# State-space layer with taps from PSUM and transposes inside its loop; cosine attention's norm, K and Q by blocks inside the experts

**Trace summary.** The page is one execution under the profiler, slowest core; times in us unless marked ns, Lnnn a source line. Parts: engine busy times, 40 slices in busy tenths (PEclk is TensorE's granted clock), DMA queues, the critical chain, the costliest instruction groups (busy, mean ns, idle before and its releaser), DMA issues.

```text
span 1514.5 us, 18325 instructions
## 1 busy us (share of the span) xinstructions
PE 1292.5 (85%) x6733; PEld 695.4 (46%) x6733; DVE 1236.0 (82%) x2291; ACT 1003.0 (66%) x1228; POOL 687.2 (45%) x266
## 2 busy tenths in 40 slices
PE   5888997888899979999799877777777789977996
PEld 4445665778577647776445411111211122222443
DVE  6865667898533485678888799999999999999898
ACT  2073336666433334443655599999999999999995
POOL 0002630000000000000600089999999999999996
PEclk9997999999899999999999899999999999999997
DMA  9500000000000000000000252322222232220000
GB/s 379 202 15 0 1 1 29 2 2 1 1 1 1 1 1 0 1 1 1 0 1 1 53 195 84 111 103 93 111 111 85 110 111 97 99 111 1 0 1 28
DMA packets 19792, 81.22 MB, mean 54 GB/s; under 512 B 5371, under 2 KB 9347, under 8 KB 10627
## 3 DMA queue, kind: packets, MB, share of 16 engines
q1 hardware_dynamic: 18838, 73.76, 13.4%
q10 hardware_dynamic: 864, 6.29, 1.0%
HBM read 76.47 MB, written 1.47 MB: 51 GB/s over the span
## 4 chain that ended last, share of the span: by engine, by line
issue 50%; DVE 24%; PE 20%; ACT 4%; DMA 1%; POOL 1%; DVEq 0%; POOLq 0%; ACTq 0%
DVE mask L2118 16%; PE ps L824 4%; PE ps L1128 4%; PE ps L739 2%; PE ps L635 1%; PE ps L1117 1%; DVE arena L1596 1%; PE ps L742 1%; PE ps L1035 1%; DMA arena<-in_adjT 1%; PE ps L747 1%; PE ps L734 1%; DVE mask L1542 1%; PE ps L700 1%; PE ps L1102 1%
## 5 line engine op out<-in xcount | busy, mean ns | idle before, releaser
L2118 DVE SCALAR_TENSOR_TENSOR mask<-ps,w_Wt,mask 128x1024 f32<-128x1024 f32 x426 | 508.1, 1271 | 1.5 <-PE ps L1022 1.5
L1430 ACT ACTIVATE ps<-ps,wstep 128x1024 f32<-128x1024 f32 x486 | 495.6, 1107 | 11.2 <-PE ps L1022 8.1
L1022 PE MATMUL ps<-arena,seld 96*128 96x512 bf16 x972 | 291.1, 385 | 77.2 <-ACT ps L1430 73.2
L545 POOL TENSOR_SCALAR arena<-arena,w_Wt 128x2048 f32<-128x2048 f32 x50 | 271.6, 5433 | 4.9
L508 POOL PARTITION_ALL_REDUCE arena<-arena x2 | 0.7, 372 | 516.0 <-DVE arena L1703 516.0
L824 PE MATMUL ps<-arena,xn 128*128 128x195 bf16 (+1 forms) x768 | 184.8, 275 | 30.2 <-DVE XT L1760 22.5
L1022 PEld LDWEIGHTS ps<-arena,seld 96*128 96x128 bf16 x972 | 64.9, 98 | 275.5 <-ACT ps L1430 249.1
L1022 PE MATMUL ps<-arena,selx 96*128 96x512 bf16 x544 | 163.6, 384 | 30.1 <-DVE mask L2118 27.1
L1326 ACT ACTIVATE xn<-arena 128x1024 bf16<-128x1024 f32 (+1 forms) x128 | 118.6, 933 | 59.0 <-PE ps L824 58.8
L824 PE MATMUL ps<-arena,XT 128*128 128x195 bf16 (+1 forms) x640 | 154.6, 283 | 0.0
L539 POOL TENSOR_TENSOR arena<-arena,mask 128x2048 f32<-128x2048 f32 x25 | 113.2, 4527 | 3.7
(11 more groups left out here) (412 smaller groups left out, 2358.2 us busy)
## 6 DMA issues: line engine op xcount, KB each, us to landing
mask<-dif_dram SPq DMA_DIRECT2D x25, 1024.0 KB, 4.6
xn<-dif_dram SPq DMA_DIRECT2D x13, 1024.0 KB, 4.5
arena<-dif_dram SPq DMA_DIRECT2D x13, 1024.0 KB, 4.7
arena<-in_adjT SPq DMA_DIRECT2D x10, 1024.0 KB, 8.3
arena<-in_adjT ACTq DMA_DIRECT2D x6, 1024.0 KB, 14.1
arena<-arena SPq DMA_DIRECT2D x12, 128.0 KB, 2.6
x<-in_x SPq DMA_DIRECT2D x1, 1024.0 KB, 7.6
w_w1e<-in_w1e SPq DMA_DIRECT2D x1, 1024.0 KB
```

Source lines behind the costliest of these rows:

```text
L545: pool.tensor_scalar(pool_max, pool_max, W["Wt"][:, 3, D - KP + k + 1:D - KP + k + 2], None, ALU.max).then_inc(pool_step_d, 1)
L1022: m = mm(ps[:, bank + b, :], sel.broadcast_to([3 * GF, P]), xg[:, g, c * BLK:(c + 1) * BLK], start=start, stop=True, skip_group_check=True)
L1430: A(state, state, ACT.Relu, bias=wstep[:, f, d + 1:d + 2]).then_inc(chain_act, 1)
L2118: V.scalar_tensor_tensor(dst, src, w, dst, ALU.add, ALU.max).then_inc(max_step, 1)
```

**Starting point.**

| what | before |
|---|---|
| median of 3 runs | 1515.55 us |
| profiled execution, its own time | 1516.2 us |
| its span | 1514.5 us |
| mean granted TensorE clock, share of full speed | 0.972 |
| TensorE matmul busy | 1292.5 us (85%) |
| VectorE busy | 1236.0 us (82%) |
| ScalarE busy | 1003.0 us (66%) |
| VectorE operation on 128x1024 out of PSUM (L2118), mean | 1271 ns |
| VectorE's masked add in the experts (L1930) | 36.1 us busy, 70.2 us idle before it, on TensorE |
| its start in three units running | 505.15, 508.65, 512.15 us |
| VectorE's mask in the attention loop (L2034) | 44.0 us busy, 39.6 us idle before it, on ScalarE |
| 16 norm transposes (L602) ahead of the attention | 2.89 us |
| one K product of a tile (L915) | 0.39 us, the next begins 0.22 us later |
| two up matmuls of 512 columns (L847) | 1.88 us |

**Computes.**

```python
x = x + L0_gnn(norm(x), adj)
x = x + mamba2(norm(x))                  # changed
x = x + L1_gnn(norm(x), adj)             # attention, 2 heads
x = x + experts(norm(x))                 # 8 experts, top 2; takes work in
x = x + cosine_attention(norm(x), adj)   # changed
x = x + L2_ffn(norm(x)); x = x + L3_gnn(norm(x), adj); x = x + L3_ffn(norm(x))

# mamba2
z, xBC, dt = split(x @ W_in)                       # 256, 384, 4 columns
xBC = silu(conv_b + sum(xp[k:k+L] * conv_w[:, k] for k in range(4)))
xh, B, C = split(xBC)                              # 256, 64, 64
dt = softplus(dt + dt_bias); dA = dt * -exp(A_log); A_cum = cumsum(dA) per chunk of 128
Y = diagonal part of each chunk + C @ state * exp(A_cum) + xh * D
Y = rmsnorm(Y * silu(z)) ; out = Y @ W_out @ W_lin + b_lin

# cosine_attention
Qn = cos_normalize(f @ Wq.T); Kn = cos_normalize(f @ Wk.T)
att = softmax(where(adj > 0, Kn @ Qn.T, NEG)); out = 0.5 * att @ f + 0.5 * f
```

**Modification.** In the state-space layer the raw copies go: VectorE reads the taps straight from the PSUM banks, in halves of 1024 columns, the two halves interleaved. The z products are made two tiles to a bank, beside the taps, and gated in one ScalarE operation each. The channel transposes of tiles 0 and 1 stay ahead of the loop; those of the other tiles run in the loop, two chunks ahead. Warm-up matmuls in a chunk go from 6 to 2, and the matmul of the new state comes after the warm-up. The 40 and 14 warm-up matmuls ahead of the loop become 10. GpSimd's first two row inputs wait only for the cumulative sums. The output bias is added to x ahead of the taps.

For the cosine attention, the norm, K, Q, the lengths (now by Newton steps on VectorE alone) and the transposes of K are cut into four blocks; those of blocks 0 to 2 run between the units of the next block of experts (the key transposes of block 2 in the attention loop), and block 3 in the first 14 steps of the attention loop.

```diff
-                    for k in range(KC - 1):
-                        i = V.scalar_tensor_tensor(conv[m], raw[:, u % 2, k:k + N], W["convw"][:, m, k:k + 1], conv[m],
-                                                   ALU.mult, ALU.add)
+                    raw = ps[:, 4 * (u % 2):4 * (u % 2) + 4, :].rearrange("p b n -> p (b n)")
+                    for h, k in taps:
+                        back = KC - 1 - k
+                        lo, hi = max(h * HALF_N, back), (h + 1) * HALF_N
+                        if k == 0:
+                            dve.wait_ge(raw_read, u * NB + 2 * h + 2)
+                        else:
+                            dve.wait_ge(dve_step, tapped[u, h, k - 1])
+                        i = V.scalar_tensor_tensor(conv[m][:, lo:hi], raw[:, lo - back:hi - back], W["convw"][:, m, k:k + 1],
+                                                   conv[m][:, lo:hi], ALU.mult, ALU.add)
...
-                        A(raw[:, u % 2, KC - 1 + b * BLK:KC - 1 + (b + 1) * BLK], ps[:, 4 * (u % 2) + b, :], ACT.Copy)
...
-        WARM = 6
+        WARM = 2
+        HALF_N = N // 2
+        TAPS = ((0, 0), (0, 1), (1, 0), (0, 2), (1, 1), (1, 2))
...
+                pe.wait_ge(conv_done, 3)
+                gated(0)
+                pe.wait_ge(conv_done, 4)
+                for g in range(1, RZ):
+                    gated(g)
                 pe.wait_ge(dA_ready, 1)
...
+                for g in range(RZ, T // 2):
+                    gated(g)
                 pe.wait_ge(acum_ready, 1)
+                keep_busy(7, 10)
...
+                pe.wait_ge(conv_done, 6)
+                channels(0)
+                channels(1)
...
                 for c in range(T):
                     if c + 1 < T:
                         rows(c + 1)
-
-                    pe.wait_ge(xdt_ready, c + 1)
-                    if c >= 2:
-                        pe.wait_ge(h_ready, c - 1)
-                    mm(ps[0:DST, 6 + c % 2, 0:DIN], xs[:, c, DIN:XB], xdd[:, c % 2, :], start=True, stop=True).then_inc(s_ps, 1)
+                    if c + 2 < T:
+                        channels(c + 2)
...
+                    pe.wait_ge(xdt_ready, c + 1)
                     pe.wait_ge(M_ready, c + 1)
+                    mm(ps[0:DST, 6 + c % 2, 0:DIN], xs[:, c, DIN:XB], xdd[:, c % 2, :],
+                       start=True, stop=True, skip_group_check=True).then_inc(s_ps, 1)
...
                 for u in range(len(units)):
+                    b, e = units[u]
+                    if b >= 2 and e == 2:
+                        pe.wait_ge(QT_ready, b - 1)
+                        key_rows(b - 2)
+                    if b and e == 4:
+                        if b >= 2:
+                            pe.wait_ge(KnT_ready, b - 1)
+                        cosine_transposes(b - 1)
+                    if b and e == 5:
+                        pe.wait_ge(o1_read, b * (E1 + 1) + 1)
+                        keys_queries(b - 1)
+                    if b and e == 7:
+                        query_rows(b - 1)
...
             def cosine():
-                keep_busy(0, 18)
-                norm_transposes(4)
...
+                    if n == 2:
+                        key_rows(2)
+                    if n == 3:
+                        cosine_transposes(3)
+                    if n == 5:
+                        keys_queries(3)
+                        query_rows(3)
+                    if n == 13:
+                        key_rows(3)
...
+                    if b and e == 0:
+                        block_root(b - 1)
+                    if b and e == 1:
+                        block_newton(b - 1, 2)
+                    if b and e == 2:
+                        block_newton(b - 1, 1)
+                        block_norm(b - 1)
+                    if b and e == 3:
+                        attended(b - 1)
+                    if b and e == 5:
+                        squares(b - 1, 0)
+                        squares(b - 1, 1)
+                    if b and e == 6:
+                        lengths_newton(b - 1, 3, first=True)
+                        lengths(b - 1)
+                    if b and e == 7:
+                        keys(b - 1)
...
+                    if n == 0:
+                        block_newton(NB - 1, 2)
+                    if n == 1:
+                        block_newton(NB - 1, 1)
+                        block_norm(NB - 1)
+                    if n == 3:
+                        attended(NB - 1)
+                    if n in (6, 7):
+                        squares(NB - 1, n - 6)
+                    if n == 8:
+                        lengths_newton(NB - 1, 1, first=True)
+                    if n == 9:
+                        lengths_newton(NB - 1, 2)
+                        lengths(NB - 1)
+                    if n == 11:
+                        keys(NB - 1)
```

More of the change, by code:

```diff
@@ L172, in build @@
         MAMBA_END = at[0]
-        raw = lay(2, KC - 1 + N, to=XS_END)
-        conv_x = [lay(N, to=ROWIN_AT), lay(N, to=MAMBA_END)]
+        conv_x = [lay(N, to=XS_END - N), lay(N, to=MAMBA_END)]
         conv = conv_x + [conv_bc]
         CONV_ORDER = (2, 0, 1)
-        RZ = 5
-        WARM = 6
+        RZ = 3
+        WARM = 2
+        HALF_N = N // 2
+        TAPS = ((0, 0), (0, 1), (1, 0), (0, 2), (1, 1), (1, 2))
+        Z_BESIDE = 5
         yT = lay(3, 2, P, to=0)
@@ L282, in build @@
         RC = 4
-        cmp = lay(RC, N, dt=BF16)
         onesb = lay(2, dt=BF16)
@@ L287, in build @@
         sw = lay(T)
-        hT2 = lay(2, H2 // P, BLK, to=T * D)
-        y2 = lay(NB, TB, D)
+        assert at[0] <= KN_AT
+        cmp = lay(RC, N, dt=BF16, to=KT_AT)
+        hT2 = lay(2, H2 // P, BLK, to=KN_AT)
+        y2 = lay(NB, TB, D, fresh=True)
         LOOP_COMPARES = {(0, 12): (0, 1), (0, 13): (2, 3), (1, 12): (4,), (1, 13): (5,), (1, 14): (6,), (1, 15): (7,),
@@ L293, in build @@
                        (2, 14): (8,), (2, 15): (9,)}
-        XN_DVE = [11 * q for q in range(6)] + [55 + T, 66 + T]
-        XN_ACT = [5 * q for q in range(6)] + [25, 30]
-        ROOTS = [q + 1 for q in range(5)] + [5, 6, 7]
+        XN_DVE = [11 * q for q in range(5)] + [44 + T, 44 + 2 * T, 55 + 2 * T]
+        XN_ACT = [5 * q for q in range(5)] + [20, 20, 25]
+        ROOTS = [q + 1 for q in range(4)] + [4, 4, 5, 6]
         cmp_ready = sem("cmp_ready"); cmp_used = sem("cmp_used")
@@ L473, in _ @@
             pool.wait_ge(x_ready, 1)
[L474 to L479, removed]
+            pool.memset(Hst[:, 0, :], 0.0).then_inc(consts, 1)
+            pool.wait_ge(acum_ready, 1)
             def rowin_of(c):
@@ L689, in mamba, with gated @@
-                keep_busy(4, 40)
+                def gated(g):
+                    if g >= RZ:
+                        pe.wait_ge(z_read, g - RZ + 1)
+                    for k in range(2):
+                        i = mm(ps[:, 4 + g % RZ, k * DIN:(k + 1) * DIN], tok(2 * g + k), W["win"][:, 0:DIN],
+                               start=True, stop=True, skip_group_check=True)
+                    i.then_inc(z_ps, 1)
+                pe.wait_ge(conv_done, 3)
+                gated(0)
+                pe.wait_ge(conv_done, 4)
@@ L690, in mamba @@
+                for g in range(1, RZ):
+                    gated(g)
                 pe.wait_ge(dA_ready, 1)
-                pe.wait_ge(raw_read, 3 * NB)
                 dA = small[:, 1, :]
[L693 to L710, removed]
@@ L711, in mamba, with channels @@
-                pe.wait_ge(acum_ready, 1)
+                mm(ps[:, 7, 0:T * NH], upper[:], dA, start=True, stop=True, skip_group_check=True)
+                mm(ps[:, 7, T * NH:2 * T * NH], ones[:], dA, start=True, stop=True, skip_group_check=True).then_inc(front_ps, 1)
+                for g in range(RZ, T // 2):
+                    gated(g)
+                pe.wait_ge(acum_ready, 1)
+                keep_busy(7, 10)
+                def channels(e):
+                    if e >= 2:
+                        pe.wait_ge(xs_ready, e - 1)
+                    pe.wait_ge(silu_done, 3 if e < T // 2 else 4)
+                    for k in range(2):
+                        tr(ps[:, 2 + e % 2, k * P:(k + 1) * P], conv_x[k][:, e * P:(e + 1) * P], ident[:])
+                    tr(ps[:, 2 + e % 2, DIN:XB], BT[:, e * P:(e + 1) * P], ident[0:DST, 0:DST]).then_inc(xs_ps, 1)
@@ L829, in _, with cosine_transposes, keys_queries, query_rows @@
             attention(A1, 2, W["WVu"], D + 4)
+            def cosine_transposes(b):
+                for t in range(b * TB, (b + 1) * TB):
+                    pe.wait_ge(xn_ready, XN_DVE[4] + t + 1)
+                    i = tr(ps[:, FRONT_BANKS[b][0], t % TB * P:(t % TB + 1) * P], xn[:, t, :], ident[:])
+                i.then_inc(xnT_ps, 1)
+            def keys_queries(b):
+                pe.wait_ge(xnT_ready, NB * 4 + b + 1)
+                for pair in range(2):
+                    bank = FRONT_BANKS[b][1 - pair]
+                    for k in range(2):
+                        t = b * TB + 2 * pair + k
```

(163 more changed lines are left out.)

80 lines of the change are left out of this document (33 added, 47 removed).

**After the run.** New time over old: 0.9729, so faster.

The changed kernel takes 1477.11 us (median of 4 runs, 1475.08 to 1479.9) against 1517.93 us of the kernel before beside it; the ratio is 0.9729, 95% interval 0.9697 to 0.9762. The prediction was 1481.5 us, range 1470 to 1496. One of the five runs of the cosine part alone, the profiled one, was disturbed and took 1672.39 us, so no row of it is used and its ratio goes by the other four.

A forecast was written before the change was run, and what follows sets the result against it. VectorE's taps were taken to bound the state-space front from 92.06 us, TensorE the state-space loop, experts and attention loop. 1515.55 - 20 - 2 - 12 = 1481.5 us, range 1470 to 1496.

The forecast's parts named there:

- three gains: State-space front 20 us, state-space loop 2 us and cosine attention net 12 us, all taken off 1515.55 us.
- The way to the state-space loop: Ahead of the state-space loop: z products beside taps, earlier row inputs, 14 transposes moved; start near 122 us, 20 us gained.
- The loop: State-space loop: TensorE full at 4.44 us a chunk, expected to fall to 4.3 us; 2 us gained.
- second bound: State-space loop: VectorE gains a 0.45 us copy and then has nearly 4 us of work itself.
- The cosine hand-over: Experts' end to first masked score: nearly all of 37 us goes; after costs in experts and attention, net 12 us gained.
- Work paid in the experts: Experts, full on TensorE: moved transposes, K, Q and query rows cost about 4.1 us a block, 12 us for three.
- Stalls in the experts from VectorE's bursts: Experts: VectorE's squares, 4.6 us a block against 2.4 us idle a unit, should cost 6 us in stalls.
- Start of the attention loop: Cosine attention: starting its loop should cost 2 us.
- The fourth block in the attention loop: Cosine attention loop: the last block adds 5 us, on TensorE.
- The way to slower: State-space loop: TensorE waits on VectorE, half clock, sixteen chunks over 7 us, stalled experts, about 1535 us; slower 0.03.

**Why the prediction was right, and which of its terms missed.**

**Outcome.** The kernel became 2.7% faster, 1517.93 to 1477.11 us (ratio 0.9729, 0.9697 to 0.9762), inside the forecast of 1470 to 1496. The main cause is work of TensorE that left the critical path or the program in the state-space layer: that part of the change alone took 1492.46 us (ratio 0.9817), two thirds of the gain. The cosine part alone took 1501.67 to 1507.49 us (0.9913), the other third, and the two add up to the whole. The total lies near the forecast partly by luck: the forecast's three gains (20, 2 and 12 us) were 10 us too low together, 44.3 us in the traces, and 4.8 us that it did not foresee were lost in stretches that were not changed.

**The way to the state-space loop: right.** The forecast had the loop start near 122 us in place of 142; the first state matmul came at 120.74. The forecast gave the gain to z products beside the taps, early row inputs and transposes moved into the loop. With the z products put back behind the taps, they stood on the chain with 9.72 us and the loop began 10.4 us later (14.2, less 3.8 that the taps themselves started later); about 2.7 of these are half clock, which TensorE showed after it had stood idle, by an estimate from the products' time at full clock. With the transposes put back ahead of the loop, the kernel was no slower in its two quicker runs (0.9722): they cost 0.57 us a chunk in the loop, nearly what they cost ahead of it. They are not a gain by themselves. The early row inputs and the output bias, now added to x ahead of the taps, were not put back alone, so their share is argued, not shown: before, GpSimd held the chain from 135.84 us to the first state matmul at 142.01, some 2.0 us of it behind VectorE's add of that bias (last section); after, TensorE did not wait for the row inputs.

**The loop: a small term, two to three times too low.** The forecast was 4.3 us a chunk and 2 us gained. The period was nearly right, 4.36 in place of 4.44, and it was TensorE that set it, busy 56.00 of 56 us; VectorE, named as a second bound, was at 44.59. But the loop took 6.1 us less (5.0, counted from the first operation of its first chunk), of which the twelve full chunks behind the first give only 1.1. The forecast overlooked both ends. In the first chunk before, TensorE had waited for GpSimd and entered the loop at half clock (0.50 from 142 to 146 us); after, at 1.00, which is worth 2.5 us. In the last three chunks there are no transposes left to make. The cut from six warm-up matmuls to two is what pays in the loop: with six put back, a chunk took 5.21 us and the layer ended 13.6 us later; the whole kernel took 1487.94 us, 10 more by the ratios, against 8 for the z products put back, and the intervals do not settle which is the larger piece. The forecast had counted the cut as paying for the transposes. It pays for those, and for a dearer order: the eight short matmuls of the masked product took 0.84 us behind the warm-up matmuls and 1.03 us behind the state matmul, with two warm-up matmuls as with six. The row of the kernel before, to be read against L755 of the kernel after:

```profile
150.87 0.84 PE ps L742 x8
```

**The cosine hand-over: right way, 12 us forecast, 16.9 seen in the trace (13 by the ratio of this part alone, interval 8 to 18).** Three terms were off:
- Work paid in the experts: 12 us forecast, 9.3 measured. Four transposes of a block cost 0.44 us of TensorE's time in a row, not 0.7; the key transposes of the third block fall into the attention loop, and its query rows (0.86 us) behind the last gelu.
- Stalls in the experts from VectorE's bursts: 6 us forecast, none measured; this step failed. From the first gelu to the last, before and then after, TensorE stood still for 0.93 us of either stretch, and in the kernel after its wait list (engine, line, waited for: us in total, times, longest) has one entry:

```profile
404.00:520.80 116.80, 115.87 (x656) 82.88 (x656) 43.48 (x182) 45.17 (x67) 0.00 (x0) 0.99 0.00 1
```
```profile
380.10:506.20 126.10, 125.17 (x728) 91.28 (x728) 72.05 (x339) 49.36 (x75) 0.00 (x0) 0.99 0.00 1
```
```profile
PE ps L903 <- ACT arena L1430: 0.9, 1, 0.9
```

- Start of the attention loop: 2 us forecast, 6.3 measured. From the last gelu to the first mask 42.0 us became 11.1; 4.8 of these the last unit takes in any case (before, from its gelu at 520.8 us to the first operation behind the experts at 525.61), so 37.2 us became 6.3. The stall that was looked for in the experts came here: the last adds of x stand behind the key lengths of the third block on VectorE, and TensorE waits for them ahead of its first scores (`pe.wait_ge(x_ready, 4)`, which the last add raises). Timeline of the kernel after:

```profile
510.51 0.17 DVE L2035 TENSOR_SCALAR arena<-arena 128x8 f32<-128x8 f32 x1
...
513.34 0.20 DVE L2049 RECIPROCAL arena<-arena 128x8 f32<-128x8 f32 x1
513.46 1.07 DVE L2107 SCALAR_TENSOR_TENSOR x<-ps,arena,x 128x128 f32<-128x128 f32 x4
...
514.63 4.45 PE L973 MATMUL ps<-arena 128*128 128x512 f32 x6 [4.04 <-issue]
```

Fifteen operations on 128x8 numbers, 0.2 us each with their waits, and the four adds behind them: TensorE stood still for 4.04 us. The fourth block in the attention loop was sized well: 5 us forecast, 4.7 measured.

**The way to slower, named but not taken.** The forecast named half clock through the state-space loop and 1535 us. The changed kernel never showed it. A neighbour did: with two warm-up matmuls and the transposes ahead of the loop, two runs of four took 1528.11 and 1530.5 us, with the loop at 0.50 in the profiled one. So half clock through the loop is possible, but not for the reason that was named, TensorE waiting on VectorE: in that profile TensorE was busy 20.00 us of every 20. What brought it on is not shown; the same kernel took 1477.32 and 1479.57 us in its other two runs.

**What was not forecast, and stays open.** 3.6 us went lost between the state-space layer and the first gelu (189.0 to 192.6 us), part of it in the gate products of the experts, which ran at half clock (a granted 0.50 from 371 to 378.5 us). Those matmuls in the kernels before and after, and in the one with six warm-up matmuls:

```profile
L837 PE MATMUL ps<-w_wg,XT x32: 256/256/362, 397.2 to 401.7; 128*128 128x8 f32 x32
```
```profile
L880 PE MATMUL ps<-w_wg,XT x32: 360/362/380, 371.2 to 377.8; 128*128 128x8 f32 x32
```
```profile
L880 PE MATMUL ps<-w_wg,XT x32: 256/256/362, 383.3 to 387.9; 128*128 128x8 f32 x32
```

All three profiles with six warm-up matmuls have 256 ns there, all four with two have 361 or 362 ns. The whole stretch follows the same line: 189.0, 189.1 and 190.1 us with six, 192.6 or 192.7 with two. So, by one profile a kernel, the loss goes with the dropped warm-up matmuls, and some 3.5 of the 13.6 us that they save are given back; how a cut in the loop reaches work some 185 us behind it stays open.

**What to carry to other kernels.**

When one engine is full in every chunk of a loop, ask of each moved piece which engine pays for it: a transpose moved into a loop that TensorE fills saved almost nothing, and four warm-up matmuls dropped there saved 0.85 us a chunk. Here the warm-up matmuls, whose results nothing uses, were a toll in a loop that kept the engine busy by its own work; with part of that work moved out as well, two runs of four were 50 us slower, the profiled one at half clock, so the two are changed and measured together, in more than one run. Work cut into blocks and slipped between the units of a full engine costs its plain time; the wait that it makes shows at the end of the stage, where the last block's small operations stand ahead of the result.

**What the runs showed of the hardware.**

In one profile TensorE held half clock for 100 us of unbroken work. In the kernel with the transposes ahead of the loop it was busy 20.00 us of every 20 from 134 to 234 us at a granted 0.50, while the same loop with six warm-up matmuls ran at full clock (1.00 from 134 to 200 us in its profile). The Trainium skill, "TensorE: Matmul & The Clock Gate", section "What's actually happening", says that "the default state is throttled, and activity releases the throttle"; here 100 us of unbroken work did not release it, so the measurement qualifies the sentence.

GpSimd and VectorE delayed each other. Before, two row inputs ran beside VectorE's bias add to x, which reads two operands from SBUF; after, they run beside the taps, whose raw operand is in PSUM. Timelines, before (the second row input shown once more by itself) and then after:

```profile
135.84 4.09 POOL L485 TENSOR_TENSOR arena<-negtri,arena 128x512 f32<-128x512 f32 x2 [61.47 <-PE ps L710]
136.10 2.93 DVE L1638 TENSOR_TENSOR x<-x,w_blin 128x2048 f32<-128x2048 f32 x1
...
136.84 3.09 POOL L485 TENSOR_TENSOR arena<-negtri,arena 128x512 f32<-128x512 f32 x1
```
```profile
86.00 2.29 DVE L1703 TENSOR_TENSOR x<-x,w_blin 128x2048 f32<-128x2048 f32 x1
...
112.54 2.60 DVE L1684 SCALAR_TENSOR_TENSOR arena<-ps,w_convw,arena 128x1024 f32<-128x1024 f32 x2
...
112.71 2.04 POOL L486 TENSOR_TENSOR arena<-negtri,arena 128x512 f32<-128x512 f32 x2 [38.19 <-DVE arena L1727]
```

The two row inputs took 4.09 us and then 2.04, the add 2.93 and then 2.29. The delay is not spread over both row inputs. The first, which was running when the add began, took its usual 1.04 us, and the add was 0.64 longer; the second, begun at 136.84 inside the add, took 3.09 and ended 0.90 us after the add. By these times each waited for the one that had begun. The Trainium skill, "SBUF — State Buffer", section "Who interferes with whom", says that a VectorE instruction with two SBUF inputs contends with a GpSimd instruction that reads SBUF, and one with at most one SBUF input, outside the 2-port modes, does not; the trace agrees. So taps from PSUM, which are no faster on VectorE (six halves 7.49 us against 7.13 for three whole ones), left GpSimd free beside them: 1.04 us for each of the two row inputs.
